# Reordered ends of a cross-attention layer, and weight copies moved from ScalarE to VectorE in two key-masked layers

## The chip, the cores and the metric

The kernel runs on the 8 cores of one Trainium2 chip: two dies of four cores, each core with its TensorE (PE in the profile; PEld its weight loads), VectorE (DVE), ScalarE (ACT), GpSimd (POOL) and SyncE (SP), which here issues transfers. The batch has 4 sequences and each is cut into two halves, so that every core does the whole chain of layers for its half. The cores do not exchange data. The metric is the time of one execution in microseconds, that of the slowest core.

## The reference

Four attention layers follow each other. In shortened form, for one of the four batch entries (x is 256x256, ctx is 512x256):

```python
def layer0(x, ctx):                              # 16 heads of 128
    for w in (weights1, weights2):               # two cross attentions on the same ctx
        h = layer_norm(x) * scale + offset
        q, k, v = h @ wq + bq, ctx @ wk + bk, ctx @ wv + bv
        k, v = append(k, bias_k), append(v, bias_v)     # one learned key and value per head
        x = x + softmax(q @ k.T / sqrt(128)) @ v @ wo + bo
    return x + gelu(layer_norm(x) @ w_fc1 + b_fc1) @ w_fc2 + b_fc2

def layer1(x, ctx, mask):                        # 32 heads of 8, additive mask
    x = x + softmax(q @ k.T / sqrt(8) + mask) @ v @ Wo + bo
    return layer_norm(x) * gamma + beta

def layer2(x, ctx, key_mask):                    # 16 heads of 16, masked keys
    a = layer_norm(ctx) * gamma + beta
    return x + tanh(gate) * (softmax(where(key_mask, q @ k.T / 4, -inf)) @ v @ Wo.T)

def layer3(ctx, latents, key_mask):              # latents: the 256 tokens from layer 2
    h = concat(ctx, latents)                     # 768 keys, 16 heads of 16
    o = softmax(where(key_mask, q @ k.T / 16, -inf)) @ v @ out_w + out_b + latents
    return gelu(rmsnorm(o) @ w1 + b1) @ w2 + b2 + latents
```

Everything is in float32.

## The kernel before

**Precision.** Every float32 operand of a large product is split into a high part (a copy in the short float32r form, made by ScalarE or VectorE) and a low part (the subtraction of that copy, made by VectorE or GpSimd). `mm3` then adds three matmuls: high x high, low x high, high x low (L33, L34, L35). So each weight and each intermediate needs a copy and a subtraction before TensorE can use it.

**Stages.** On every core the stages follow each other: `attention0`, the two cross attentions of the first layer as two passes (0 to some 304 us); its MLP (to 324); `masked_attention`, the second layer (to 411); `key_masked_attention`, once for the third layer (to 470) and once for the fourth (to 529); the last MLP. The order of work on every engine is written out by hand, as one program per engine with semaphores between them. Each engine works strictly in its own order.

**The first layer.** A pass has 8 pairs of heads and 4 tiles for each (32 tiles per pass, numbered g = 0 to 63). For a tile TensorE makes `scores(g)`; VectorE takes the maximum (`tile_max`, L851); ScalarE makes the exponentials; VectorE the denominator and its inverse (`inverse_sum`, L860 and L862); GpSimd normalises them to `probs` (L456); TensorE turns the tile (`turn(g)`, L610), ScalarE and VectorE split the result, and TensorE multiplies it by the values (`mix`) and by the output weights (`out`). The scores run two tiles ahead. Between the tiles come chunks: products that make the queries, keys and values of later pairs (`("q", p)`, `("k0", p)`, `("v0", p)`...), named by `slot_chunks(g)`; `FIRST_CHUNKS` and `NEXT_CHUNKS` are those ahead of a pass's first turn. All engines go through the same lists. `SPLIT_SLOT[g]` names the weights that are split at tile g, and `MLP_HIGH` and `MLP_LOW` the tiles at which the eight pieces of the MLP's first weights get their high copy and, on GpSimd, their low part (L285).

At the start TensorE transposes the normalised rows and the context (`ctok`, in two halves). ScalarE makes `ctx_hi`, VectorE `ctx_lo` (L904). VectorE also makes `learned_weights` (L884), products of the query weights with the learned keys, which TensorE needs for the learned key's logits (L549, with `bq_lk` in L550).

**The masked layer.** SP copies keys and queries by transfers into stacked layouts, an order given by `load_keys`, `load_queries` and `load_terms`.

**The key-masked layers.** A layer has NG = 4 groups of 4 heads. In the third layer a group has 4 steps, in the fourth 3, and each step has two score blocks for which VectorE takes maxima (L2184 and L2186 to L2192). The loops run over G = 2 to NG + 2, as a pipeline: in turn G, TensorE makes the scores of group G (if there is one), the turned scores of group G - 2 (L2003), on which ScalarE makes the exponentials (L2107), and the products with the values (`av`, L2013) one step behind; then the sums go through VectorE's copy (L2229), a transpose, ScalarE's copy (`back_sb`, L2140), VectorE's reciprocal and GpSimd's product into `attn` (L1887). So in the turns G = 4 to 6 TensorE makes no new scores. Beside this the next stage's weights are split: `SplitWeights.high` on ScalarE (L977), `SplitWeights.low` on GpSimd (L983); four pieces in the third layer, eight in the fourth. `idle_products` (L41) are 128x512 matmuls whose result nobody reads.

## Time and profile before

| | |
|---|---|
| times of the runs shown | 548.82, 550.4, 552.99 us (median 550.4) |
| the profiled execution | 548.87 us; the span of its slowest core, core 0, is 547.1 us |
| spans of the cores | 547.1, 536.9, 543.4, 539.7, 542.1, 541.1, 540.8, 537.4 us |
| busy on core 0 | PE 501.8, VectorE 381.6, ScalarE 319.2, GpSimd 224.2 us |

The span goes from the first to the last instruction of a core; the execution's time has some more around it. A row of a timeline gives the start and the duration in us, the engine, the line, the operation, what it writes and reads, and in brackets how long the engine stood idle before it and what it was released by. A row with x2 or x4 joins instructions that follow each other.

### The profile page before, as it was taken

To read this page: it belongs to the slowest core of one execution; us is meant where nothing else is said; L and a number is where in the kernel's file an instruction comes from. 1 tells how busy PE (TensorE), PEld (TensorE's weight loads), DVE (VectorE), ACT (ScalarE), POOL (GpSimd) and SP (SyncE) were. 2 spreads that over 40 slices of the span, in tenths; PEclk is the share of its full clock that TensorE was granted. 3 is DMA by queue.
4 is the path that set the end of the run, shared out by engine and by line. 5 is a ranking of instruction groups with operands and counts; after the bars stand their busy time and mean duration, and the time that the engine had idled before them with its cause. 6 is when DMAs were issued, how large, how long until landed. Compare 5 with 4: busy or idle time off the path is not lost. (4 is left out here: it accounts for less than half of the span.)

```text
span 547.1 us, 11115 instructions; the slowest of 8 cores (536.9 to 547.1 us)
## 1 busy us (share of the span) xinstructions
PE 501.8 (92%) x3853; PEld 395.9 (72%) x3853; DVE 381.6 (70%) x1033; ACT 319.2 (58%) x713; POOL 224.2 (41%) x308
## 2 busy tenths in 40 slices
PE   6899999999998699999997999999998898899886
PEld 6678899898887599998987786344446553667665
DVE  3499998899986788987785567678525881455325
ACT  3366766566754676666675444467754577254833
POOL 3067656655650676665487025142111023200530
PEclk8699999999999999999998998599999999989979
DMA  7941014121121011112200246201000010004000
GB/s 172 330 158 60 4 55 135 59 98 44 35 71 47 2 58 59 59 41 69 96 1 2 81 140 185 54 10 42 16 1 0 7 73 4 0 1 155 2 12 11
DMA packets 15755, 33.48 MB, mean 61 GB/s; under 512 B 2610, under 2 KB 7571, under 8 KB 15316
## 3 DMA queue, kind: packets, MB, share of 16 engines
q1 hardware_dynamic: 15268, 31.98, 18.8%
q10 hardware_dynamic: 432, 0.79, 0.6%
q8 instruction: 32, 0.52, 0.4%
q14 instruction: 23, 0.19, 0.1%
HBM read 29.76 MB, written 0.13 MB: 55 GB/s over the span
## 5 line engine op out<-in xcount | busy, mean ns | idle before, releaser
L456 POOL TENSOR_TENSOR probs<-probs,denom 128x512 f32<-128x512 f32 x64 | 66.7, 1042 | 56.8 <-DVE denom L862 56.5
L449 POOL TENSOR_TENSOR w_lo<-lent,w_hi 128x512 fp32r<-128x512 f32 x32 | 41.5, 1295 | 26.3 <-DVE w_hi L386 15.2
L851 DVE CUSTOM_DVE_ANT_0 junk<-bank,zeros,lk_logit 128x512 bf16<-128x512 f32 x64 | 47.6, 744 | 5.3 <-PE bank L35 3.6
L1617 DVE CUSTOM_DVE_ANT_0 l1masked<-bank,l1mask 128x512 f32<-128x512 f32 x64 | 41.5, 689 | 13.0 <-PE bank L1438 8.4
L728 ACT ACTIVATE probs<-bank,neg_max 128x512 f32<-128x512 f32 x64 | 44.0, 688 | 9.0 <-DVE neg_max L851 9.0
L868 DVE TENSOR_TENSOR pt_lo<-bank,pt_hi 128x512 fp32r<-128x512 f32 x64 | 43.6, 681 | 5.0 <-ACT pt_hi L739 4.9
L610 PE MATMUL bank<-ident,probs 128*128 128x128 f32 x256 | 39.5, 277 | 7.4 <-POOL probs L456 7.2
L1559 ACT ACTIVATE l1pt<-bank 128x512 f32<-128x512 f32 x64 | 34.7, 595 | 19.6 <-PE bank L1469 19.1
L739 ACT ACTIVATE pt_hi<-bank 128x512 fp32r<-128x512 f32 x64 | 38.1, 595 | 12.5 <-PE bank L610 12.5
L610 PEld LDWEIGHTS bank<-ident,probs 128*128 128x128 f32 x256 | 29.8, 141 | 15.7 <-POOL probs L456 11.8
L704 ACT ACTIVATE k_hi<-bank,cols 128x512 fp32r<-128x512 f32 x32 | 22.0, 688 | 31.2 <-PE bank L35 31.1
L33 PE MATMUL bank<-pt_hi,v_hi 128*128 128x256 f32 x128 | 38.4, 300 | 0.0
L33 PE MATMUL bank<-w_hi,ctx_hi 128*128 128x256 f32 x128 | 36.4, 284 | 0.1
L41 PE MATMUL bank<-ctx_hi 128*128 128x512 f32 x113 | 34.0, 440 | 2.4 <-PEq L1781 1.0
L34 PE MATMUL bank<-w_lo,ctx_hi 128*128 128x256 f32 x128 | 35.9, 280 | 0.0
L35 PE MATMUL bank<-w_hi,ctx_lo 128*128 128x256 f32 x128 | 35.9, 280 | 0.0
L34 PE MATMUL bank<-pt_lo,v_hi 128*128 128x256 f32 x128 | 35.9, 280 | 0.0
L35 PE MATMUL bank<-pt_hi,v_lo 128*128 128x256 f32 x128 | 35.8, 280 | 0.0
L860 DVE TENSOR_TENSOR denom<-total,learned_e 128x1 f32<-128x1 f32 x64 | 32.0, 501 | 3.3 <-ACT learned_e L731 3.3
L449 POOL TENSOR_TENSOR w_lo<-fcraw,w_hi 128x512 fp32r<-128x512 f32 x16 | 20.7, 1294 | 32.5 <-DVE w_hi L386 32.5
L884 DVE CUSTOM_DVE_ANT_0 lk_products<-fcraw,lent 128x128 f32<-128x128 f32 x64 | 29.8, 518 | 4.4 <-DMA lent<-in_lk_dram 4.4
L814 DVE SCALAR_TENSOR_TENSOR k_lo<-bank,cols,k_hi 128x512 fp32r<-128x512 f32 x32 | 23.6, 739 | 7.6 <-ACT k_hi L704 7.5
(417 smaller groups left out, 1592.1 us busy)
## 6 DMA issues: line engine op xcount, KB each, us to landing
lent<-in_kv_dram SPq DMA_DIRECT2D x15, 512.0 KB, 3.4
fcraw<-in_wq_dram SPq DMA_DIRECT2D x9, 256.0 KB, 4.4
wo_raw<-in_wo_dram SPq DMA_DIRECT2D x1, 2048.0 KB
wo_raw<-in_wo_dram SPq DMA_DIRECT2D x8, 256.0 KB, 3.7
fcraw<-in_fc_dram SPq DMA_DIRECT2D x2, 1024.0 KB, 7.7
fcraw<-in_l_w_dram SPq DMA_DIRECT2D x2, 1024.0 KB, 5.1
fcraw<-in_mlp_dram SPq DMA_DIRECT2D x2, 1024.0 KB, 6.3
fcraw<-in_wq_dram SPq DMA_DIRECT2D x1, 1536.0 KB, 19.2
```

The lines of the kernel that those rows point to most:

```text
L33: pe.matmul(out, lh, rh, start=start, stop=False, **kw)
L34: pe.matmul(out, lh, rl, start=False, stop=False, **kw)
L35: return pe.matmul(out, ll, rh, start=False, stop=stop, **kw)
L449: pool.tensor_tensor(w_lo[:, p % 2, at:at + 2], raw, w_hi[:, p % 2, at:at + 2].bitcast(FP32), ALU.subtract).then_inc(w_split, 1)
L456: pool.tensor_tensor(probs[:, g % RING, :], probs[:, g % RING, :], denom[:, at].broadcast_to([P, S]), ALU.mult)\
L610: last = pe.transpose(t_bank(g)[:, s * P:(s + 1) * P], probs[:, g % RING, s * P:(s + 1) * P], sh.ident[:])
L728: act.activation(probs[:, g % RING, :], s_bank(g), ACT.Exp, bias=neg_max[:, at], scale=SC0, accum_out=total[:, at]).then_inc(exp_ready, 1)
L739: act.activation(pt_hi[:, u % 2, :, g % QT * P:(g % QT + 1) * P], t_bank(g).rearrange("p (s q) -> p s q", s=ST), ACT.Copy).then_inc(pt_hig ...
L851: dve.tensor_tensor_reduce(out=junk[:, g % 2, :], in0=s_bank(g), in1=zeros[:].broadcast_to([P, S]), scale=-SC0, scalar=lk_logit[:, qt, h:h ...
L868: dve.tensor_tensor(pt_lo[:, u % 2, :, part], t_bank(g).rearrange("p (s q) -> p s q", s=ST), pt_hi[:, u % 2, :, part].bitcast(FP32), ALU.s ...
L1559: act.activation(pt[n % 2][:, g, :, :], t_bank(("st", G, s)).rearrange("p (s q) -> p s q", s=2), ACT.Exp).then_inc(exp_done, 1)
L1617: dve.tensor_tensor_reduce(out=masked[:, n % 2:n % 2 + 1, :], in0=s_bank(n).rearrange("p (c k) -> p c k", c=1), in1=mask[:, qt:qt + 1, :], ...
```

## The change

It has five places.

- At the first layer's start, TensorE makes eight idle transposes between the context's two halves; VectorE makes `ctx_lo` and the high copy of the first value weights ahead of both `learned_weights`, not between and behind them.
- Where the second pass begins, the chunk of the query weights 9 moves from ahead of the tiles into the slot of the pass's first tile, that is behind the scores of the pass's third tile and ahead of its first turn; on ScalarE and VectorE it so comes behind an exponential, a maximum and an inverse sum. The scaling and splitting of the normalised rows moves on these two engines one chunk ahead (n == 2 for n == 3).
- Towards the second pass's end the split of the last query weights moves two tiles ahead, and so do the eight pieces of the MLP's weights (copy and low part).
- In the masked layer SP issues the first queries ahead of the second keys.
- In both key-masked layers the high copies of the next weights go from ScalarE to VectorE, two in each turn from G = 3 on, at the end of steps 1 and 2; TensorE waits ahead of turn 4 until all maxima are taken; and from then on it makes one idle product in each step.

```diff
--- before.py
+++ after.py
@@ -123,8 +123,8 @@
     p, j = divmod(g, TP)
     made = {0: ("k0", p + 1), 1: ("k1", p + 1), 2: ("v0", p + 1), 3: ("v1", p + 1)}[j]
     made = [made] if made[1] < PAIRS and p != NP0 else []
-    if g == 0:
-        made.append(("q", 1))
+    if g % TILES0 == 0:
+        made.append(("q", p + 1))
     if j == 2 and p % NP0 < NP0 - 2:
         made.append(("q", p + 2))
     for first, end in LK_PARTS:
@@ -140,7 +140,7 @@
 FIRST_CHUNKS = [[("q", 0), ("k0", 0), ("lk", 0, 0, EARLY_PAIRS)],
                 [("k0", NP0 + 1), ("k1", NP0 + 1), ("v0", NP0 + 1), ("v1", NP0 + 1), ("q", NP0), ("lk", 1, 0, NP0)]]
 LENT_BANKS = {("v0", NP0 + 1): 2, ("v1", NP0 + 1): 3}
-NEXT_CHUNKS = [[("k1", 0), ("v0", 0), ("v1", 0)], [("q", NP0 + 1)]]
+NEXT_CHUNKS = [[("k1", 0), ("v0", 0), ("v1", 0)], []]
 CHUNKS0 = []
 for _a in range(PASSES):
     CHUNKS0 += FIRST_CHUNKS[_a] + NEXT_CHUNKS[_a]
@@ -172,6 +172,8 @@
         _kinds = [("q", _p + 2)], [("k", _p + 2)], [("q", _p + 3)], [("v", _p + 2)]
     else:
         _kinds = [("k", _p + 2)], [("o", _p - 1)], [("o", _p) if _p % NP0 == NP0 - 1 else ("q", _p + 3)], [("v", _p + 2)]
+        if _p == PAIRS - 4:
+            _kinds = [("k", _p + 2), ("q", _p + 3)], [("o", _p - 1)], [], [("v", _p + 2)]
     for _j, _made in enumerate(_kinds):
         SPLIT_SLOT[_p * TP + _j] = [x for x in _made if x[1] < PAIRS]
         SPLITS0 += SPLIT_SLOT[_p * TP + _j]
@@ -183,8 +185,8 @@
 
 
 
-MLP_HIGH = {TILES0 + 22 + i: i for i in range(8)}
-MLP_LOW = {TILES0 + 23 + i: i for i in range(8)}
+MLP_HIGH = {TILES0 + 20 + i: i for i in range(8)}
+MLP_LOW = {TILES0 + 21 + i: i for i in range(8)}
 
 
 LK_SLOT = {0: [2], 2: [3], 4: [4], 6: [5], 8: [6], 10: [7]}
@@ -647,6 +649,8 @@
                         last = pe.transpose(sh.one(2 + k)[:, t * P:(t + 1) * P], ctok[:, t, k * P:(k + 1) * P], sh.ident[:])
                     if half:
                         last.then_inc(ctx_turned, 1)
+                if half == 0:
+                    idle_turns(8)
             for a in range(PASSES):
                 first = a * TILES0
                 for n, x in enumerate(FIRST_CHUNKS[a]):
@@ -758,7 +762,7 @@
             for a in range(PASSES):
                 first = a * TILES0
                 for n, x in enumerate(FIRST_CHUNKS[a]):
-                    if a and n == 3:
+                    if a and n == 2:
                         scaled(a)
                     high(x)
                 exp(first)
@@ -898,18 +902,18 @@
             norm.normalise(dve, sh.xs, 0)
             high_weights(dve, "q", 0)
             split_normed(0)
-            learned_weights(0)
             for k in range(KD):
                 dve.wait_ge(ctx_high, k + 1)
                 dve.tensor_tensor(sh.ctx_lo[:, k, :], sh.one(2 + k), sh.ctx_hi[:, k, :].bitcast(FP32), ALU.subtract).then_inc(ctx_low, 1)
+            high_weights(dve, "v", 0)
+            learned_weights(0)
             learned_weights(1)
-            high_weights(dve, "v", 0)
             dve.wait_ge(cols_loaded, 16)
             dve.tensor_tensor(bq_lk[:], cols[:, :, COL_BQ], cols[:, :, COL_LK], ALU.mult).then_inc(bq_lk_ready, 1)
             for a in range(PASSES):
                 first = a * TILES0
                 for n, x in enumerate(FIRST_CHUNKS[a]):
-                    if a and n == 3:
+                    if a and n == 2:
                         split_normed(a)
                     low(x)
                 dve.wait_ge(blank_ready, 1)
@@ -976,6 +980,13 @@
                 act.wait_ge(self.loaded, 16 * len(self.sources))
             act.activation(self.hi[:, i, :], self.raw[:, i, :], ACT.Copy).then_inc(self.high_done, 1)
 
+    def high_copies(self, dve, pieces):
+        for i in pieces:
+            if i < self.pieces:
+                if i == 0:
+                    dve.wait_ge(self.loaded, 16 * len(self.sources))
+                dve.tensor_copy(self.hi[:, i, :], self.raw[:, i, :]).then_inc(self.high_done, 1)
+
     def low(self, pool, pieces):
         for i in pieces:
             if i < self.pieces:
@@ -1361,8 +1372,8 @@
 
             next_weights.load(sp)
             load_keys(0)
+            load_queries(0)
             load_keys(1)
-            load_queries(0)
             early.load_terms(sp)
             load_shift(0)
             load_queries(1)
@@ -2038,7 +2049,11 @@
             idle_products(pe, sh, sh.one(3), 10)
             pe.wait_ge(values_blank, 2)
             for G in range(2, NG + 3):
+                if G == NG:
+                    pe.wait_ge(max_done, NG * NS)
                 for step in range(STEPS):
+                    if G >= NG:
+                        idle_products(pe, sh, sh.one(0), 1)
                     for x in products_due((G - 2) * STEPS + step):
                         av(*x)
                     if step == 1 and G - 1 < NG:
@@ -2131,8 +2146,6 @@
                         shift_copies(G - 1)
                     if G - 2 < NG:
                         exp(G - 2, s)
-                    if s % 3 == 1 and G >= 3:
-                        next_weights.high(act, (2 * G - 6 + s // 3,) if s // 3 < 2 else ())
                 if G - 3 >= 0:
                     act.wait_ge(back_done, G - 2)
                     if G - 3 > 0:
@@ -2235,6 +2248,8 @@
                         if done:
                             dve.wait_ge(back_used, done)
                         dve.reciprocal(inv[:], back_sb[:].rearrange("p t (h d) -> p t h d", h=4)[:, :, :, HD]).then_inc(inv_ready, 1)
+                    if G >= 3 and step in (1, 2):
+                        next_weights.high_copies(dve, (2 * G - 7 + step,))
 
             for t in range(LQT):
                 dve.tensor_tensor(dest[:, t, :], sh.xs[:, t, :], rows[:, D:2 * D], ALU.add).then_inc(bias_added, 1)
```

## Rows read from the trace of the kernel before

**Rows 1.** The page's head, TensorE's busy time (part 1) and its clock slices (part 2).

```profile
span 547.1 us, 11115 instructions; the slowest of 8 cores (536.9 to 547.1 us)
...
PE 501.8 (92%) x3853; PEld 395.9 (72%) x3853; DVE 381.6 (70%) x1033; ACT 319.2 (58%) x713; POOL 224.2 (41%) x308
...
PEclk8699999999999999999998998599999999989979
```

**Rows 2.** The cores: span and mean granted TensorE clock.

```profile
core 0: 547.1 us, clock 0.955
...
core 2: 543.4 us, clock 0.958
```

**Rows 3.** TensorE's timeline, 7 to 22 us: start, duration, instruction, [idle before and its releaser].

```profile
10.62 1.12 PE L647 MATMUL bank<-ident,ctok 128*128 128x128 f32 x4 [2.48 <-DMA ctok<-in_ctx_dram]
...
16.05 0.47 PE L33 MATMUL bank<-ctx_hi,w_hi 128*128 128x512 f32 x1 [2.07 <-DVE ctx_lo L904]
...
18.62 1.02 PE L549 MATMUL bank<-wq_lk,h_full 128*128 128x4 f32 x4 [0.38 <-DVE q_lo L809]
```

**Rows 4.** TensorE's timeline at the second pass's beginning.

```profile
182.05 0.66 PE L610 MATMUL bank<-ident,probs 128*128 128x128 f32 x4 [2.36 <-POOL probs L456]
```

**Rows 5.** TensorE's timeline at the second pass's end.

```profile
296.50 0.91 PE L610 MATMUL bank<-ident,probs 128*128 128x128 f32 x4 [2.21 <-POOL probs L456]
```

**Rows 6.** ScalarE's timeline in the third layer's last groups.

```profile
451.56 1.09 ACT L2107 ACTIVATE l2pt<-bank 128x512 f32<-128x512 f32 x2
452.53 0.64 ACT L977 ACTIVATE fclo<-fcraw 128x512 fp32r<-128x512 f32 x1
453.05 0.25 ACT L2113 ACTIVATE l2shift_hi<-bank 8x128 fp32r<-8x128 f32 x1
...
457.53 1.09 ACT L2107 ACTIVATE l2pt<-bank 128x512 f32<-128x512 f32 x2
```

**Rows 7.** VectorE's timeline, 7 to 22 us.

```profile
14.36 0.29 DVE L884 CUSTOM_DVE_ANT_0 lk_products<-fcraw,lent 128x128 f32<-128x128 f32 x1 [4.41 <-DMA lent<-in_lk_dram]
...
15.21 1.28 DVE L904 TENSOR_TENSOR ctx_lo<-bank,ctx_hi 128x512 fp32r<-128x512 f32 x2
...
17.26 0.42 DVE L386 CAST w_hi<-lent 128x512 fp32r<-128x512 f32 x1
```

**Rows 8.** VectorE's timeline at the second pass's beginning.

```profile
179.74 0.88 DVE L809 SCALAR_TENSOR_TENSOR q_lo<-bank,cols,q_hi 128x256 fp32r<-128x256 f32 x2 [1.27 <-ACT q_hi L698]
180.53 0.15 DVE L860 TENSOR_TENSOR denom<-total,learned_e 128x1 f32<-128x1 f32 x1
```

**Rows 9.** VectorE's timeline at the second pass's end.

```profile
293.91 1.21 DVE L860 TENSOR_TENSOR denom<-total,learned_e 128x1 f32<-128x1 f32 x1 [1.47 <-ACT learned_e L731]
```

**Rows 10.** Line 860, all 64 instructions: shortest, median and longest in ns.

```profile
L860 DVE TENSOR_TENSOR denom<-total,learned_e x64: 146/500/1236, 31.1 to 293.9; 128x1 f32<-128x1 f32 x64
```

**Rows 11.** GpSimd's timeline at the second pass's end.

```profile
293.84 1.28 POOL L285 TENSOR_TENSOR fclo<-fcraw,fchi 128x512 fp32r<-128x512 f32 x1
```

**Rows 12.** Busy time of each engine by stretch, core 0; PEclk is the granted clock.

```profile
296.00:300.00 4.00, 3.50 (x18) 3.50 (x19) 0.94 (x2) 0.87 (x2) 3.05 (x4) 0.59 0.00 0
...
340.00:358.00 18.00, 17.21 (x106) 6.63 (x108) 11.45 (x37) 6.78 (x14) 2.13 (x3) 0.50 0.25 63
```

**Rows 13.** VectorE's timeline in the masked stage.

```profile
335.20 0.69 DVE L1617 CUSTOM_DVE_ANT_0 l1masked<-bank,l1mask 128x512 f32<-128x512 f32 x1 [0.22 <-PE bank L1438]
```

**Rows 14.** VectorE's timeline in the third layer's last groups.

```profile
449.85 1.29 DVE L2184 TENSOR_REDUCE l2neg_max<-bank 128x1 f32<-128x512 f32 x2 [0.22 <-PE bank L1975]
```

**Rows 15.** TensorE's timeline in the third layer's last groups.

```profile
450.36 0.64 PE L2013 MATMUL bank<-l2pt,l2values 128*32 128x256 f32 x8
```

**Rows 16.** TensorE's timeline at the fourth layer's end.

```profile
522.33 2.48 PE L41 MATMUL bank<-ctx_hi 128*128 128x512 f32 x5
```

**Rows 17.** GpSimd's timeline at the fourth layer's end.

```profile
522.17 2.69 POOL L983 TENSOR_TENSOR last_lo<-fcraw,fchi 128x512 fp32r<-128x512 f32 x2
```

**Rows 18.** VectorE's timeline, 26 to 31 us.

```profile
28.10 1.48 DVE L386 CAST w_hi<-fcraw 128x512 fp32r<-128x512 f32 x1
```

## The prediction, made before the changed kernel ran

> **What bounds the kernel now.** I read the span and TensorE's share first [rows 1], then the cores [rows 2]. TensorE is busy for 92% of the span, so what can be won lies in its few pauses and in stretches at the lower clock. Core 0 sets the time, 547.1 us, and the next core (core 2) needs 543.4 us with almost the same mean clock. The work is the same on all cores, so a saving counts in full only if all of the long ones get it. After that I read, for each place that the diff touches, the engine's own rows and the wait in brackets at a row's end. Four such waits matter: 2.48 us and 2.07 us on TensorE at the start [rows 3], 2.36 us where the second pass begins [rows 4], 2.21 us where it ends [rows 5]. In the two key-masked stages ScalarE is the engine that never rests, and the weight copies lie between its exponentials [rows 6].
>
> The profiled execution took 548.87 us, 1.77 us more than its span. It is near the fastest of the runs shown (548.82); the median 550.4 is 1.5 us above it. The sum below is made against 548.87 and then set between the two bases. A change under 1% (5.5 us) is about what a measurement of this kernel can't tell from none.
>
> **Start of the first layer.** TensorE waits until 16.05 for ctx_lo, the low part of the context [rows 3]. VectorE makes it at 15.21, because learned_weights(0) stands before it and is itself held by a load until 14.36 [rows 7]. The high part, on ScalarE, doesn't wait for that load. With ctx_lo ahead, the key chunk can begin some 2.5 us earlier. But the small product behind it, at 18.62 (it was released by q_lo [rows 3]), needs both learned_weights, then bq_lk and q_lo. Behind the load VectorE has today two learned_weights of 0.85 us (14.36 to 15.21 [rows 7]), ctx_lo of 1.28, the copy for v0 of 0.42, bq_lk and q_lo. ctx_lo and the copy go ahead of the load: 1.7 us off the path. Against it, the second learned_weights now comes 1.28 us earlier and may wait 0.1 to 0.4 us for its own load. I take **-1.3 us** for that product and the first scores behind it. The bounds are -0.5 (the second load comes late, or a later load holds the scores) and -2.5 (TensorE's clock, below full here, stays up). The eight idle transposes stand in the 2.48 us wait [rows 3] and cost nothing as long as the context's second half arrives after them; without that cover they would cost twice the 1.12 us that four real ones take there [rows 3]. Nobody loses by the earlier v0.
>
> **Start of the second pass.** TensorE waits 2.36 us for probs [rows 4]. VectorE has q9's low part in its way: it idles 1.27 us for ScalarE's q_hi, works 0.88 us on q_lo, and only then comes the denominator, at 180.53 [rows 8], for which GpSimd's probs wait. The change puts q9 behind the next scores. Then the denominator is 1.27 + 0.88 = 2.15 us earlier at most; I estimate that 0.45 of it stays as a wait for the sum that ScalarE's exponential leaves. TensorE loses nothing: q9's twelve small products run inside the wait. But they run at its end, and hold the first turn for some 0.5 us. I take **-1.2 us**, bounds -0.5 and -2. The move of the normalised rows' split by one chunk (n == 2) I price at nothing: the same VectorE instructions stand before the same chunk in either order. If they were in the way it would cost one half-width subtraction, bounded by the 0.42 us of the full-width copy [rows 7].
>
> **End of the second pass.** TensorE waits 2.21 us for the last probs [rows 5]. The denominator before it took 1.21 us [rows 9], where the shortest of its 64 takes 0.146 [rows 10], and it ended as GpSimd's split did, at 293.84 + 1.28 = 295.12 [rows 11]. So one-column work on VectorE stood still beside a GpSimd subtraction. The slots of these splits move two tiles ahead, none falls on the last tiles any more, and 1.21 - 0.15 leaves **-1.1 us** (-0.6 to -1.3: another split of GpSimd's, for the output weights, ends at about the same moment). The Trainium skill, "SBUF — State Buffer", section "Who interferes with whom", states it as a rule: a VectorE instruction with two inputs in SBUF and a GpSimd one that reads SBUF exclude each other for the whole instruction. By that rule the denominator waits for the whole rest of the split; the trace agrees, by the 1.21 us and the common end. Behind the wait, TensorE ran at 0.59 of its clock from 296 to 300 with 3.50 us busy [rows 12]; at full clock that is 2.06 us. Whether a wait of 1.1 us instead of 2.2 leaves the clock up is open, so I count some 40% of the 1.4 us: **-0.6 us** (0 to -1.4). The slots to which the splits, their copies and their loads go lie in a stretch where TensorE works without a pause; that work hides them. Without it each would cost its 1.28 us [rows 11]. On SP the loads pass no other load that is needed sooner.
>
> **Masked stage.** SP issues the first queries before the second keys. The first scores come earlier, but VectorE takes them up at 335.20 after a pause of only 0.22 us [rows 13], so that is the whole gain; the second keys land later, and a loss of up to 0.7 us is possible where the mask terms are queued behind them. **0**, bounds -0.2 to +0.7.
>
> **Third layer (four pieces).** ScalarE loses four copies of 0.64 us, of which 0.52 counts (from 452.53 to the next instruction at 453.05 [rows 6]), two per group. They go to VectorE, 0.42 us each [rows 7]. Two stand in the third group behind the first maxima; the last maxima, 449.85 to 451.14 [rows 14], slide by 0.84 less the 0.22 us pause before them, to about 451.75. Today nobody cares. But the change adds a wait on all maxima ahead of TensorE's first product of the next group, which now starts at 450.36 [rows 15]. Everything behind it on TensorE (products, turned scores, and with them ScalarE's exponentials) starts 1.4 us later. That group's exponentials now last from 451.56 to 457.53, 5.97 us [rows 6]. Without two copies they'd need 4.9; TensorE's step with one more idle product (about 0.25 us, half of 2.48/5 at the lower clock [rows 16]) holds them at about 5.3. So 0.7 of the 1.4 us is given back there, the next group has no copies to save, and two groups of idle products add 0.3: **+1.0 us** (-0.3 if TensorE catches up, +1.6 if it is bound by the idle products throughout).
>
> **Fourth layer (eight pieces).** The same wait delays its last groups by about 0.5 us, since only one copy stands before the last maxima. Two groups lose two copies on ScalarE (-2.1), the idle products give back 0.5, so the last exponentials end 1.05 us earlier. But the last two pieces' copies can now only follow VectorE's last av copy; they take 0.84 us there, and GpSimd's two splits of 2.69 us stand behind them and before the last attended block [rows 17]. So **-0.3 us** of 1.05 remains (+0.7 to -2: the five idle products at 0.50 us each [rows 16] show half clock here, which may or may not lift). A copy on VectorE can also stand: one of the first layer took 1.48 us [rows 18] where the usual one takes 0.42 [rows 7], and the 1.06 us too many, is what a copy that meets a split of GpSimd's would add, in either layer. The Trainium skill, "SBUF — State Buffer", section "Who interferes with whom", has a rule that speaks against the move: a copy in VectorE's two-port mode and any GpSimd instruction lock each other out. By that rule every copy that meets a split pays its rest; the 1.48 us agree.
>
> **Sum.** -1.3 - 1.2 - 1.1 - 0.6 + 0 + 1.0 - 0.3 = -3.5 us. That is 545.4 from the profiled execution and 546.9 from the median; I take **546.0**.
>
> **Rivals.**
> - *The clock comes back as well.* All of the 1.4 us at the pass's end, 2.5 instead of 1.3 at the start, 1.3 in the fourth layer's tail: -3.5 - 0.8 - 1.2 - 1.3 = -6.8, about **542.5**. For it: each of these stretches follows a wait that becomes shorter. Against: the 2.07 us and 2.36 us waits [rows 3, 4] are of the same length, and by the page's clock slices the stretch around the first ran low and that around the second hardly [rows 1], so a wait alone doesn't decide. Chance 0.27.
> - *The key-masked stages eat it.* Their new wait takes the full 1.4 us in the third layer and 1.0 in the fourth, copies stand behind splits, as the 1.48 us one [rows 18], and the first-layer gain shrinks to its lower bounds (0.5 + 0.5 + 0.6): -1.6 + 1.6 + 0.7 = +0.7, so about **550**. If the copies and reorderings were no work on any path (the change doesn't do what it says), the time is the same. Chance 0.22.
> - *Slower: the half-clock stretch of the masked stage grows.* From 340 to 358 TensorE runs at 0.50 with 17.21 us busy [rows 12]: it never pauses and yet doesn't get its clock back. The change shifts the start of exactly this stage. If the stretch goes on over the stage's next 12 us, up to 12 us are added: -3.5 + 12 = +8.5, **557**. It outweighs the sum's gain from 3.5 us of added time, that is 7 us of work more at half clock, and 1% from 9 us of added time. Against it: nothing in the diff gives TensorE less to do there. Chance 0.08.
> - The forecast, 545 to 548: chance 0.43.
>
> **How the numbers follow.** The range leaves out the longest stretch at half clock and the deepest clock gain: 541.5 to 550.5. Faster by over 1% (below 544.9) holds the clock case and a part of the forecast's lower edge: 0.27 + 0.10 = 0.37. Slower by over 1% (above 555.9): 0.07. Same: 0.56.
>
> **What would show it.** The product behind the first key chunk at about 17.3 instead of 18.62. TensorE's wait before the second pass's first turn down from 2.36, with q9's chunk inside, and the denominator there not behind q_lo. The last denominator at 0.15 us and a wait of about 1.1 before the last turn. In the third layer TensorE's fifth group waiting on the last maximum, the exponentials of the last group starting 0.7 us later against the stage's begin. In the fourth the last exponential earlier by about 1 us, and the last attended block hardly. I am wrong if the added idle products buy a clock that I don't count, or if TensorE's new wait is empty because VectorE is ahead.

## The result, and the profile after

The changed kernel took 561.6 us (median of 6 runs, 557.6 to 566.2), the kernel before 549.9 us (median of 6, 548.8 to 557.1). The ratio is 1.023, with a 95% interval of 1.017 to 1.029: it is slower, and the forecast of 546 missed with its range. The profiled execution took 563.39 us. In all that follows times are medians of all executions, while ratios leave out disturbed ones, in which the cores of one die run below the others' clock, and a kernel with too few others has no ratio.

The head of the page after, its TensorE row and its clock slices, in answer to [rows 1]:

```profile
span 561.6 us, 11189 instructions; the slowest of 8 cores (546.4 to 561.6 us)
...
PE 521.0 (93%) x3890; PEld 404.5 (72%) x3890; DVE 385.7 (69%) x1045; ACT 314.4 (56%) x701; POOL 224.5 (40%) x308
...
PEclk9799999999999999999999986899999957999579
```

TensorE is busier than before (521.0 against 501.8 us) with 37 instructions more, and slices of 5 to 7 tenths stand at three places of the right half; before, such slices of the right half stood at the masked stage and, a single one of 7, near the end. The cores, in answer to [rows 2]:

```profile
core 0: 554.6 us, clock 0.952
...
core 3: 561.6 us, clock 0.934
core 4: 546.4 us, clock 0.974
```

The slowest core has the lowest clock, and the spans lie 15.2 us apart (10.2 before). The next table splits the span at events that each kernel has, as a mean over the 8 cores of one profile each, in us. The first column ends with TensorE's first turn of probabilities in the first layer, the second with its last such turn; "masked" are the exponentials of the second layer; the columns "third" and "fourth" go from the second group's exponentials of those layers to the last attended block; "to end" stops at the last computation, some 3 us ahead of the span's end.

| kernel | to first turn | first to last turn | to masked | masked | to third | third | to fourth | fourth | to end | sum |
|---|---|---|---|---|---|---|---|---|---|---|
| before | 30.86 | 263.24 | 50.47 | 55.37 | 41.40 | 20.81 | 39.19 | 18.60 | 17.90 | 537.8 |
| after | 31.97 | 261.62 | 50.21 | 55.92 | 41.47 | 25.73 | 40.06 | 24.80 | 17.63 | 549.4 |
| difference | +1.1 | -1.6 | -0.3 | +0.55 | +0.1 | +4.9 | +0.9 | +6.2 | -0.3 | +11.6 |

The sum's +11.6 us is a mean over the cores; the medians differ by 11.7 us, the slowest cores of the two profiles by 14.5. Nearly all of it, +11.1, comes from the third and fourth layers' stages, where the sum of the prediction had +0.7. The +0.9 between these two layers stays unexplained: the other kernels below have 39.2 to 40.8 us there.

**These two stages, read on two cores.** TensorE's timeline of core 3 in the third layer, from the wait that the change added (start, duration, instruction, [idle before and its releaser]):

```profile
446.71 0.58 PE L41 MATMUL bank<-ctx_hi 128*128 128x512 f32 x1 [0.88 <-DVE l2neg_max L2197]
447.23 1.08 PE L2024 MATMUL bank<-l2pt,l2values 128*32 128x256 f32 x8
448.24 0.80 PE L2014 MATMUL bank<-l2q_stack,l2k_stack 51*128 51x256 f32 x4
448.96 0.79 PE L41 MATMUL bank<-ctx_hi 128*128 128x512 f32 x1
449.69 1.08 PE L2024 MATMUL bank<-l2pt,l2values 128*32 128x256 f32 x8
```

The same place on core 4:

```profile
445.21 0.49 PE L41 MATMUL bank<-ctx_hi 128*128 128x512 f32 x1 [0.94 <-DVE l2neg_max L2197]
445.63 0.64 PE L2024 MATMUL bank<-l2pt,l2values 128*32 128x256 f32 x8
446.20 0.50 PE L2014 MATMUL bank<-l2q_stack,l2k_stack 51*128 51x256 f32 x4
446.63 0.50 PE L41 MATMUL bank<-ctx_hi 128*128 128x512 f32 x1
```

Before, the products of [rows 15] followed without a wait and without the idle product (L41) ahead of them. Now both cores wait some 0.9 us on the last maximum. On core 4 a step then takes 446.63 - 445.21 = 1.42 us, of which the idle product's share is 445.63 - 445.21 = 0.42. On core 3 it takes 0.73 (448.96 to 449.69) + 1.01 + 0.72 = 2.46 us: the same instructions at half clock. In the fourth layer, core 3 again:

```profile
517.38 0.50 PE L41 MATMUL bank<-ctx_hi 128*128 128x512 f32 x1 [0.81 <-DVE l3neg_parts L2201]
517.81 0.65 PE L2024 MATMUL bank<-l3pt,l3values 128*32 128x128 f32 x16
518.39 0.90 PE L2014 MATMUL bank<-l3q_stack,l3k_stack 51*128 51x128 f32 x8
519.21 0.79 PE L41 MATMUL bank<-ctx_hi 128*128 128x512 f32 x1
519.94 1.08 PE L2024 MATMUL bank<-l3pt,l3values 128*32 128x128 f32 x16
```

The first product behind the wait still runs at full clock (0.50 us), the second idle product at half (0.79). The windows of core 3 (length, busy time and count of each engine, then the granted clock, the DMA share and GB/s):

```profile
17.00:24.00 7.00, 6.69 (x22) 5.88 (x23) 2.60 (x7) 0.96 (x3) 0.00 (x0) 0.52 1.03 325
290.00:300.00 10.00, 8.87 (x66) 8.06 (x65) 3.56 (x8) 4.71 (x10) 3.72 (x4) 1.00 0.00 0
341.00:355.00 14.00, 13.58 (x112) 5.87 (x112) 7.81 (x25) 6.52 (x15) 2.79 (x4) 0.51 0.06 21
447.00:471.00 24.00, 24.00 (x129) 9.77 (x128) 1.95 (x7) 9.78 (x20) 4.53 (x9) 0.50 0.01 1
...
518.00:539.00 21.00, 21.00 (x192) 13.60 (x185) 3.66 (x13) 7.67 (x17) 8.48 (x10) 0.52 0.00 1
```

For 24 us in the third layer and 21 us in the fourth TensorE is busy without a gap, at 1.2 GHz instead of 2.4. Such a stretch, of 20.5 us, begins right behind the added wait of the fourth layer on 5 of the 8 cores (0, 3, 5, 6, 7), and before on none; behind the wait of the third layer there is one of 23.9 us on core 3, and cores 0 and 5 have 6.8 us.

**The first layer.** TensorE's timeline of core 3 at the start, where [rows 3] stood:

```profile
13.90 0.40 PE L35 MATMUL bank<-ctx_hi,w_lo 128*128 128x512 f32 x1
17.31 1.01 PE L551 MATMUL bank<-wq_lk,h_full 128*128 128x4 f32 x4 [3.01 <-DVE q_lo L813]
...
19.89 0.77 PE L33 MATMUL bank<-k_hi,q_hi 128*128 128x512 f32 x1
```

VectorE's, where [rows 7] stood:

```profile
11.05 1.27 DVE L907 TENSOR_TENSOR ctx_lo<-bank,ctx_hi 128x512 fp32r<-128x512 f32 x2
12.25 0.41 DVE L388 CAST w_hi<-lent 128x512 fp32r<-128x512 f32 x1
14.32 0.29 DVE L888 CUSTOM_DVE_ANT_0 lk_products<-fcraw,lent 128x128 f32<-128x128 f32 x1 [1.67 <-DMA lent<-in_lk_dram]
...
16.39 0.87 DVE L813 SCALAR_TENSOR_TENSOR q_lo<-bank,cols,q_hi 128x256 fp32r<-128x256 f32 x2
```

ctx_lo and the copy went ahead of the load, as the change says, and the key chunk is done at 14.3. But the two waits of 2.48 and 2.07 us that core 0 had before have become one of 3.01 us here (3.0 to 3.4 on all eight cores), and around its end the clock falls: it is 0.52 from 17 to 24 us (the window above). VectorE at the second pass's beginning and end, in answer to [rows 8, 9], and TensorE at its beginning and end, in answer to [rows 4, 5]:

```profile
178.55 0.16 DVE L864 TENSOR_TENSOR denom<-total,learned_e 128x1 f32<-128x1 f32 x1
...
180.02 0.88 DVE L813 SCALAR_TENSOR_TENSOR q_lo<-bank,cols,q_hi 128x256 fp32r<-128x256 f32 x2 [1.12 <-ACT q_hi L702]
...
290.85 0.50 DVE L864 TENSOR_TENSOR denom<-total,learned_e 128x1 f32<-128x1 f32 x1 [0.95 <-ACT learned_e L735]
```

```profile
178.95 0.60 PE L612 MATMUL bank<-ident,probs 128*128 128x128 f32 x4
...
292.71 0.65 PE L612 MATMUL bank<-ident,probs 128*128 128x128 f32 x4 [0.96 <-POOL probs L458]
```

The denominator comes ahead of q_lo, the second pass's first turn follows its chunk without a wait (2.36 before), the last turn waits 0.96 us (2.21 before), and the clock around it is 1.00 (window 290 to 300; 0.59 from 296 to 300 before [rows 12]).

### The profile page after: what moved, and what is told of

The parts are those of the page before. It is cut to its first block and busy times, and to the rows that moved or that the text cites. A ratio compares the mean times of both kernels' runs of the same rounds, so it can differ in the third digit from the quotient of the medians.

```text
span 561.6 us, 11189 instructions; the slowest of 8 cores (546.4 to 561.6 us)
## 1 busy us (share of the span) xinstructions
PE 521.0 (93%) x3890; PEld 404.5 (72%) x3890; DVE 385.7 (69%) x1045; ACT 314.4 (56%) x701; POOL 224.5 (40%) x308
## 5 line engine op out<-in xcount | busy, mean ns | idle before, releaser
L41 PE MATMUL bank<-ctx_hi 128*128 128x512 f32 x134 | 48.3, 478 | 4.1 <-PEq L1792 1.0
L612 PE MATMUL bank<-ident,probs 128*128 128x128 f32 x256 | 39.2, 276 | 3.9 <-POOL probs L458 3.6
L41 PEld LDWEIGHTS bank<-ctx_hi 128*128 128x128 f32 x134 | 27.3, 215 | 15.0 <-issue 8.9
L864 DVE TENSOR_TENSOR denom<-total,learned_e 128x1 f32<-128x1 f32 x64 | 31.2, 488 | 3.7 <-ACT learned_e L735 3.7
```

The costliest lines, as they stand in the source:

```text
L41: pe.matmul(bank, sh.ctx_hi[:, 0, 0:P], sh.ctx_hi[:, 0, :], start=True, stop=True)
L612: last = pe.transpose(t_bank(g)[:, s * P:(s + 1) * P], probs[:, g % RING, s * P:(s + 1) * P], sh.ident[:])
```

## Experiments

My theory after this look: the added idle products and the wait cost the time, in two ways, as work on TensorE's path and by the half-clock stretch behind the wait. The rival: the copies on VectorE do it, standing behind GpSimd's splits and holding the maxima.

**e1, no idle products.**

```
                 for step in range(STEPS):
-                    if G >= NG:
-                        idle_products(pe, sh, sh.one(0), 1)
```

> The changed kernel without the one idle product per step in the key-masked layers; the wait ahead of turn 4 and the copies on VectorE stay. Theory A (the idle products: each holds TensorE for some 0.43 us of a 1.43 us step, make it the bound engine and keep a half-clock stretch going): 548 to 551 us, ratio to the kernel before 0.995 to 1.003, half-clock stretches in the fourth layer back to 3.4 to 7 us. Theory B (the gap that the new wait makes ahead of turn 4 lets the clock fall): the 20 us stretches at half clock stay, 556 us or more. Theory C (the copies on VectorE hold up the maxima): the first two turns stay slow, about 555.

Measured: 1.011 [0.999, 1.023] against before, 552.9 us. The third stage falls from 25.73 to 21.76, the fourth from 24.80 to 18.17; the wait stays. Core 0, TensorE behind the wait in the fourth layer:

```profile
503.44 0.64 PE L2024 MATMUL bank<-l3pt,l3values 128*32 128x128 f32 x16 [0.82 <-DVE l3neg_parts L2199]
504.01 0.66 PE L2014 MATMUL bank<-l3q_stack,l3k_stack 51*128 51x128 f32 x8
504.61 0.64 PE L2024 MATMUL bank<-l3pt,l3values 128*32 128x128 f32 x16
```

The pause is the same 0.82 us, and no core's clock falls behind it in the fourth layer. In the third it does on one core (6), for 17.1 us. That core alone does not convict the pause: before, without this wait, core 4 has 10.2 us at half clock at the same place (450.4 to 460.6), behind a wait of 0.91 us for ScalarE.

**e2, the copies alone of the key-masked part** (e1 without the wait as well; all else as changed).

```
-                if G == NG:
-                    pe.wait_ge(max_done, NG * NS)
```

> As the run without idle products, and the wait ahead of turn 4 removed as well; of the key-masked change only the copies on VectorE are left. Theory A: 546 to 549, at most 1 us better than without idle products alone. Theory B: the whole loss is gone only here, some 8 us below the run with the wait. Theory C: no better than with the wait, 553 or more.

Measured: 0.997 [0.993, 1.001], 548.1 us; stages 20.04 and 17.56, both shorter than before (20.81, 18.60). The rival falls: in their stages the copies cost nothing, they gain. The tail takes more than the fourth layer's 1.04 us back, though: from the last attended block to the end it takes 19.24 us (17.90 before), since on 6 of the 8 cores a stretch at half clock falls there and the tail needs 19.9 us.

**e3, the third and fourth layers as before**, the first layer and the masked order as changed: the function key_masked_attention is that of the kernel before.

> The changed kernel with both key-masked layers as before; first layer and masked layer changed. All three theories: 546 to 549 us, ratio 0.993 to 1.0, with the last turn of the first layer's second pass 1.8 us nearer to its first scores than before. If the first or the masked layer has a part in the loss: above 553.

Measured: 0.998 [0.992, 1.004], 548.9 us; stages 20.80 and 18.59, as before to 0.01 us.

**e9, the key-masked part alone** on the kernel before: the opposite cut.

> The kernel before with the key-masked layers' change alone (copies on VectorE, wait, one idle product per step); first and masked layer as before. If the loss lies there alone and the rest of the change is a gain of some 2 us: 1.0 to 1.5 us per layer more at full clock, 20 us stretches at half clock in the fourth layer on about half of the cores, 560 to 566 us, ratio 1.02 to 1.03. If the first or masked layer brings the clock's fall along: below 556.

Measured: 1.028 [1.022, 1.035], 566.2 us; stages 24.81 and 24.69, 5 of 8 cores with the long half-clock stretch in the fourth layer. With e3 this settles where the loss is: the key-masked part loses it all, and 1.028 x 0.998 = 1.026 is the whole within its interval.

**e4, the copies back on ScalarE**, wait and idle products kept.

```
+                    if s % 3 == 1 and G >= 3:
+                        next_weights.high(act, (2 * G - 6 + s // 3,) if s // 3 < 2 else ())
...
-                    if G >= 3 and step in (1, 2):
-                        next_weights.high_copies(dve, (2 * G - 7 + step,))
```

> The changed kernel with the weight copies back on ScalarE; wait and idle products stay. Theory A: the loss stays or grows, 558 to 566 us, with half-clock stretches of about 20 us in the fourth layer on most cores. Theory B: 556 to 562. Theory C: 549 to 551.

Measured: 1.015 [1.006, 1.024], 556.6 us; stages 23.52 and 21.83. Slower without any copy moved: the wait and the idle products are enough. The long stretch in the fourth layer is on 3 cores (0, 2, 6), though the wait there is only 0.31 us, since no copy stands on VectorE ahead of the last maximum. Core 0:

```profile
505.79 0.49 PE L41 MATMUL bank<-ctx_hi 128*128 128x512 f32 x1 [0.31 <-DVE l3neg_parts L2203]
```

**e5, two idle products per step**, and **e14, the same with the copies on ScalarE**.

```
-                        idle_products(pe, sh, sh.one(0), 1)
+                        idle_products(pe, sh, sh.one(0), 2)
```

> The changed kernel with two idle products per step in the key-masked layers instead of one. Theory A (each idle product holds TensorE for some 0.43 us and TensorE is the bound engine there): in the third layer the step between the third and the fourth group's exponentials goes from 6.10 to about 7.8 us, and in all 21 steps of both layers some 8 us are added at full clock, 567 to 572 us. Rival (idle products hold the clock up, one is too few): the half-clock stretches of 20 us in the fourth layer disappear, 8 us are won on the slowest cores against those 8, 558 to 563.

Measured: no ratio; its profiled run took 554.6 us. Stages 26.48 and 21.74.

> As the run with the copies back on ScalarE (wait and one idle product per step, three of eight cores with a 20 us stretch at half clock in the fourth layer), but with two idle products per step. If more idle work holds the clock up: no such stretch on any core, and the spans of all cores within 4 us of each other. If it does not, and the run with two was chance: stretches on three or more cores, with the slowest core above 560.

Measured: 1.0145 [1.004, 1.0245], 557.5 us; stages 26.43 and 20.94. In the fourth layer no core loses the clock behind the wait in either. In the third e5 does on core 6, for 6.8 us; e14 has 20.5 us at half clock on core 1, which begin at 434.5, ahead of its wait. TensorE of e5, core 0, in the fourth layer, and that stretch as a window:

```profile
512.82 0.73 PE L41 MATMUL bank<-ctx_hi 128*128 128x512 f32 x2 [0.82 <-DVE l3neg_parts L2201]
513.48 0.64 PE L2024 MATMUL bank<-l3pt,l3values 128*32 128x128 f32 x16
514.06 0.66 PE L2014 MATMUL bank<-l3q_stack,l3k_stack 51*128 51x128 f32 x8
```

```profile
509.00:530.00 21.00, 18.77 (x257) 12.23 (x247) 8.75 (x23) 11.20 (x26) 11.95 (x13) 1.00 0.01 2
```

So the fourth layer is 3 us shorter with twice the idle products than with one, since the clock stays. The third layer, where the changed kernel lost the clock on few cores, pays for the second product. Between cores at full clock the second product adds 26.10 - 23.57 = 2.53 us in the third layer (12 products, 0.21 us each), much as the first one does below.

**e6 and e11, the idle products from turn 5 on only:** e6 with the wait at turn 5 too, e11 with the wait at turn 4 as in the change.

```
e6:
-                if G == NG:
-                    pe.wait_ge(max_done, NG * NS)
+                if G == NG + 1:
+                    pe.wait_ge(max_done, NG * NS)
e6 and e11:
-                    if G >= NG:
+                    if G > NG:
                         idle_products(pe, sh, sh.one(0), 1)
```

> The changed kernel with its wait and its idle products from turn 5 on instead of turn 4. The wait then finds all maxima long taken. Theory A with the idle products as cause of the fall of the clock: half-clock stretches of about 20 us remain in the fourth layer on some cores, starting one turn later; 554 to 559. Rival (the pause before turn 4 lets the clock fall and the idle products then keep the stretch going): no long stretch there, 550 to 553.

Measured: no ratio; its profiled run took 549.7 us. At turn 5 the maxima are long done, so the wait is empty: stages 22.24 and 18.19, no long stretch on any core in the fourth layer. But the tail is 19.52 us.

> The changed kernel with the full wait ahead of turn 4 and the idle products from turn 5 on alone. If pause and idle product must come together for the clock to stay down: 20 us stretches appear in the fourth layer on some cores, 556 to 560. If only idle products in turn 4 itself do it: none, and the layers' steps at full clock are those without idle products in turn 4 and with them later, 553 to 555.

Measured: 1.008 [1.003, 1.014], 558.6 us; stages 25.31 and 19.80. Its nine executions lie between 547.4 and 573.5 us. With the pause back, long stretches behind it are back too: core 5 in the fourth layer (TensorE at 0.53 from 509 to 527 us, all 18.00 us busy) and core 0 with 20.5 us in the third. Core 2 has 34.1 us in the third, but from 436.0 us on, well ahead of its wait, which ends at 448.97.

**e10, the pause taken away and the idle products kept:** they go to the bank of an earlier score, so that they need to wait for two maxima less.

```
-                    pe.wait_ge(max_done, NG * NS)
+                    pe.wait_ge(max_done, NG * NS - 2)
...
-                        idle_products(pe, sh, sh.one(0), 1)
+                        idle_products(pe, sh, s_bank(NG * NS - 3), 1)
```

> The changed kernel with one idle product per step from turn 4 on, written to another score bank, so that the wait ahead of turn 4 needs all but the last two maxima and is over some 1.3 us earlier. If the pause of that wait lets the clock fall: no 20 us stretch at half clock in the fourth layer, 553 to 555. If the idle products alone do it: stretches of 20 us on about half of the cores as in the changed kernel, 558 or more.

Measured: 1.003 [0.999, 1.007], 550.0 us; stages 22.57 and 18.80. The spans of the cores lie 6.6 us apart. TensorE of core 4, the slowest, in the fourth layer, and its window:

```profile
510.00 0.33 PE L2034 MATMUL bank<-ident,l3av_sb 128*128 128x128 f32 x1
510.08 0.47 PE L41 MATMUL bank<-ctx_hi 128*128 128x512 f32 x1
510.49 0.64 PE L2024 MATMUL bank<-l3pt,l3values 128*32 128x128 f32 x16
511.06 0.67 PE L2014 MATMUL bank<-l3q_stack,l3k_stack 51*128 51x128 f32 x8
```

```profile
509.00:527.00 18.00, 16.02 (x221) 10.83 (x214) 7.68 (x22) 10.08 (x24) 12.14 (x14) 0.99 0.01 2
```

The idle product follows at once, no long stretch occurs in the fourth layer on any core, and with only the wait and that bank altered the ratio falls from 1.023 to 1.003. On cores at full clock the two stages take 22.36 and 18.80 us, 2.3 us less in sum than in the changed kernel; the rest of the gain is the clock's. This is the experiment that names the wait. But a pause of about this length does not do it alone. Before, core 0, in the fourth layer:

```profile
514.26 0.66 PE L2003 MATMUL bank<-l3q_stack,l3k_stack 51*128 51x128 f32 x8 [0.69 <-ACT l3pt L2107]
```

All eight cores have this pause and keep the full clock for some 7 us behind it. Only behind a later one of 0.83 us, ahead of the last product with the values, does the clock fall on all eight, and it is back after 3.4 to 6.8 us.

**e13, the start alone** on the kernel before (ctx_lo and the copy ahead of learned_weights, eight idle transposes).

> The kernel before with the change at the first layer's start alone: eight idle transposes, the context's low part and the first value weights' copy ahead of the learned weights. Theory (TensorE's waits, two before, become one of some 3 us ahead of the learned key's product, and the clock falls behind it): the first turn comes at 31.9 us in the mean of the cores instead of 30.2, the total 1 to 2 us longer. Rival (as forecast, the product comes 1.3 us earlier): first turn at 29, total 1 us shorter.

Measured: 1.001 [0.996, 1.006], 551.1 us, but to the first turn it takes 32.15 us (30.86 before). Core 0:

```profile
19.49 1.01 PE L549 MATMUL bank<-wq_lk,h_full 128*128 128x4 f32 x4 [3.15 <-DVE q_lo L811]
```

**e7, the copies, with the masked order as before** (e2 with SP issuing both keys first).

> The first layer's changes and the copies on VectorE in both key-masked layers, without the wait and the idle products, and the masked layer's transfers issued as before. Theory D (the earlier queries start TensorE's idle and score products a microsecond earlier, the mask terms still arrive when they did, and the half-clock stretch behind them gets longer): the stretch from 340 us on is 10 us again on most cores, 545 to 547. Rival (the transfers' order does not matter): as with the changed order, 548.

Measured: 0.998 [0.990, 1.005], 551.0 us. The masked stage has 55.80 us, against 56.44 in e2; kernels with the same masked code have 55.20 (e5) to 56.44, so the order can't be told from none. The stretch at half clock from some 340 us on is of 10 us on two cores alone, so the theory that the order lengthens it is not borne out.

**e8 and e12, the parts that gain.** e8: the second pass's two ends as changed, the copies on VectorE in the third layer alone, all else (start, masked order, fourth layer) as before. e12: e8, and in the fourth layer six pieces on VectorE, the last two on ScalarE.

```
e12, against the changed kernel (start and masked order are those of before):
-                        idle_products(pe, sh, sh.one(0), 1)
-                    pe.wait_ge(max_done, NG * NS)
...
+                    if s % 3 == 1 and G == 6 and next_weights.pieces > 6:
+                        act.wait_ge(next_weights.high_done, 6)
+                        next_weights.high(act, (6 + s // 3,))
...
-                        next_weights.high_copies(dve, (2 * G - 7 + step,))
+                        next_weights.high_copies(dve, (2 * G - 7 + step,) if 2 * G - 7 + step < 6 else ())
```

> The kernel before with the changes at the second pass's beginning and end, and the copies on VectorE in the third layer alone; the start, the masked layer and the fourth layer as before. If the terms measured stage by stage add up (1.8 to 3 us from the first layer, 0.5 from the third): 546 to 547.5 us, ratio 0.992 to 0.996, and the fourth layer's last stretch at 17.4 us instead of 19.9. If the start has a gain of its own that is lost here: 548 to 549.

Measured: no ratio; its profiled run took 545.2 us. Stages 20.57 and 18.59, first to last turn 261.78, to the first turn 29.93.

> As the run with the parts that gain (second pass's beginning and end, copies on VectorE in the third layer), and in the fourth layer the first six of the eight copies on VectorE, the last two on ScalarE, which is free when they are due. No wait, no idle product. The fourth layer from its second group to its last attended block: 17.1 us instead of 18.6 before and 17.56 with all eight on VectorE; total 545 to 547, ratio 0.990 to 0.996, if the last stage's clock doesn't take it back (2.5 us on each core where it does).

Measured: **0.993 [0.989, 0.997]**, 546.3 us: 0.7% faster than the kernel before, with an interval clear of 1. Its profiled run took 549.7 us; of that profile I read only the fourth layer's stage, which is alike on all its cores: 16.75 us (18.60 before). GpSimd's last split of e12, on core 1, ahead of its last attended block:

```profile
512.25 2.69 POOL L992 TENSOR_TENSOR last_lo<-fcraw,fchi 128x512 fp32r<-128x512 f32 x2
514.91 0.28 POOL L1896 TENSOR_TENSOR l3attn<-l3back_sb,l3inv 128x64 f32<-128x64 f32 x1
```

It starts without a wait. In e2, core 4, it waits for VectorE's last copies:

```profile
517.30 2.79 POOL L994 TENSOR_TENSOR last_lo<-fcraw,fchi 128x512 fp32r<-128x512 f32 x2 [0.71 <-DVE fchi L988]
520.06 0.29 POOL L1898 TENSOR_TENSOR l3attn<-l3back_sb,l3inv 128x64 f32<-128x64 f32 x1
```

## Why the prediction was wrong

**The steps that failed are those of the third and fourth layers**, +1.0 and -0.3 us. Measured: +4.9 and +6.2. On cores that keep the full clock the stages go from 20.41 to 23.57 and from 18.60 to 19.88 us, and single steps of the undoing give the parts:

| part | third layer | fourth layer | from |
|---|---|---|---|
| copies on VectorE | -0.48 | -1.04 | e2 against before |
| wait | +0.96 | +0.63 | e1 against e2 |
| one idle product per step | +2.68 (12 products) | +1.69 (9 products) | after against e1 |
| sum | +3.16 | +1.28 | |
| clock, mean over the cores | +1.8 | +4.9 | the rest to +4.9 and +6.2 |

- **The wait** was sized 1.4 us in the third layer and about 0.5 in the fourth. It costs 0.96 and 0.63, as a pause of TensorE of 0.8 to 0.9: right in kind.
- **The copies.** In the third layer the sum let them give back 0.7 of the 1.4 us in the group behind the wait. With the copies alone (e2) that group takes 6.12 us, not less than the 5.97 before; the gain comes one group later. In the fourth layer the last exponentials come 1.55 us earlier in e2 (2.1 in the sum), and 0.5 of it stays behind GpSimd's splits, a cost that the prediction had named.
- **The idle products were mis-sized.** The sum has 0.7 us for the twelve of the third layer (0.4 where the group goes from 4.9 to 5.3 us, 0.3 in the later groups) and 0.5 for the nine of the fourth. Measured: 2.68 and 1.69 us, or 0.22 and 0.19 us each. The prediction took 0.25 us for one and let ScalarE's part hide most of them. But one takes 0.42 us of TensorE's step (core 4 above), which is 1.42 us with it. Without it and without the wait (e2), on a core at full clock, two later groups take 5.35 and 4.83 us for their four steps, or 1.34 and 1.21 us each. So TensorE becomes the bound engine in these steps, as core 4 of the changed kernel shows by a window in the third layer with no rest, where e2 has 4.47 us busy of 5.00 (core 4, 454 to 459 us):

```profile
451.00:457.00 6.00, 6.00 (x58) 2.75 (x54) 0.75 (x3) 4.62 (x9) 1.82 (x3) 1.00 0.00 0
```

- **The bound** of +1.6 "throughout" was too low as well: +3.16 at full clock. Two of the signs that the prediction named went the other way or further, on cores at full clock: the third layer's last group starts 1.64 us later, not 0.7, and the fourth layer's last exponential ends 0.52 us later, not 1 earlier.
- **The clock had no term in the sum for these two stages.** The mechanism was among the rivals (TensorE never pauses and yet doesn't get its clock back), but put in the masked stage, at 8%, and "nothing in the diff gives TensorE less to do". That this rival's 557 comes nearest to the measured time is luck: the masked stage grew by 0.55 us. What did it is the wait, priced in time alone, together with one idle product per step. In the fourth layer the nine kernels without the wait (or with one that is over in time: e6, e10) have no long stretch on any of their 72 cores. With the wait and one idle product per step from turn 4 on there are 13 on 24 cores (after and e9 5 each, e4 3), with idle products from turn 5 on 1 on 8 (e11), with none or two per step none (e1, e5, e14). The pause need not be long: it is 0.31 us in e4. At half clock a step of the third layer takes 2.46 us instead of 1.42, and TensorE runs without a gap; the fourth layer takes some 27.7 us on such cores instead of 19.88. The slowest of 8 cores sets the time: one core that meets it in both layers is enough. Why the clock does not come back in all that time, and why two idle products hold it, stays open: no run tells it apart. The counts come from one profile of each kernel; the ratios (1.028 for e9, 1.003 for e10) come from several rounds.

The Trainium skill, "TensorE: Matmul & The Clock Gate", section "HAM oscillation — how this bites in real kernels", describes a kernel in which waits of 3 to 5 us between bursts of products throttle the clock again and again, each burst starting cold. The traces agree that the clock falls behind a wait. They differ in its length, 0.81 us ahead of 517.38, and in that the burst does not start cold: the first idle product takes 0.50 us, the next 0.79.

**The start** was to give -1.3 us and cost +1.1. VectorE did as forecast, and the product behind the key chunk came at 17.31 on core 3 and at 16.8 on core 0 (18.62 before). But core 0's row was one draw, and 17.31 where about 17.3 was forecast is luck: the small product starts at 18.22 in the mean over the cores before and at 18.02 after. The first of the learned weights' products, which waits for its load on all eight cores before and on four after, starts at 13.74 and 14.31 in the mean. What the earlier chunk does instead is leave one wait of 3.0 us or more ahead of the small product and the scores, and the clock is low behind it: between the small product and the first turn for 3.3 us before and 6.1 after. The first scores start at 19.89 and 20.31, the first turn at 30.86 and 31.97, all means over the cores. That the clock makes this difference is argued from these figures; no run separates it. Over all profiles the four kernels with the old start reach the first turn at 29.7 to 30.9 us and the twelve with the new one at 31.2 to 32.4: +1.8 us. In the whole time this can't be told from nothing (e13).

**The second pass** was right in its places, less in size. -1.2 and -1.1 came to -1.6 together (-1.3 to -1.7 in the other kernels with this part): the last denominator takes 0.50 us, not 0.15 (0.50 is the median of the 64 in [rows 10], 0.15 their shortest), and the last turn's wait is 0.96 as forecast (about 1.1). The clock behind it is back, but the stage to the masked one gains only 0.3 us of the 0.6. **The masked stage** was 0 by the sum; +0.55 lies within what kernels with the same code there show.

**A copy beside a split** was met too. Core 4 after, in the third layer, VectorE and GpSimd:

```profile
449.75 1.37 DVE L988 CAST fclo<-fcraw 128x512 fp32r<-128x512 f32 x1
```

```profile
449.56 1.27 POOL L994 TENSOR_TENSOR fclo<-fcraw,fclo 128x512 fp32r<-128x512 f32 x1
```

The copy ends 0.29 us after the split does, and takes 1.37 us instead of 0.42 [rows 7]. The Trainium skill, "SBUF — State Buffer", section "Who interferes with whom", says that a VectorE instruction in a two-port mode and a GpSimd one exclude each other for the whole instruction, and the row agrees. It cost nothing here: e2 gains with such copies in it.

The gains that were real are the second pass and the copies. e12 keeps both and leaves out the new start: -1.85 us in the fourth layer, and from first to last turn e8, with the same first layer, shows -1.5.

## What to carry to other kernels

- Price filler work on an engine against the step of the stage, not against its idle time: once its step is longer than that of the engine which paces the stage, filler is paid for (here 0.2 of an idle product's 0.42 us, 21 times, and 0.21 us for each second one). Doubling or dropping it shows the price in one run.
- A wait put in front of an engine is also a pause in its work. One strict wait (0.3 to 0.9 us here), followed by work that then runs without a gap, can cost the clock of what follows, many times the wait itself; see first whether a looser wait will do, as another bank for the filler did here (1.023 to 1.003).
- Read a load's landing on all cores before counting on it: core 0's timeline gave the start 1.3 us that the mean over the cores doesn't have.

## What was not expected of the hardware

TensorE's clock stayed at its lower level for 17 to 24 us while the engine was busy for all of that time (24.00 of 24.00 us in the third layer, at 0.50). In the fourth layer it began only in kernels with the added wait, behind a pause of 0.3 to 0.8 us, on some cores and not on others with the same instructions (core 3 and not core 4 above). More filler per step prevented it there (e5, e14: 0 of 8 cores each), and no filler at all did as well (e1: 0 of 8). In the third layer it is not tied to that wait: e8, which has neither the wait nor the idle products, has 17.1 us on core 5, from 434.7 us on, busy for all of it too.
